# Expert weights of a Macaron block: each part loaded by three transfers of 512 columns instead of one of 1536

### What does this kernel compute?

```python
def moe(h, gate_w, w_gate, w_up, w_down):          # h: 512 columns, 64 experts, inner size 384
    p, i = top_k(softmax(h @ gate_w.T), 8)         # 8 experts per token
    p = p / p.sum(-1)
    # of each expert: at most 128 tokens, in order of token
    y = (silu(h_e @ w_gate[e].T) * (h_e @ w_up[e].T)) @ w_down[e].T
    return sum of p * y over a token's experts

x = x + 0.5 * moe(layernorm(x), ...)               # x: 2 x 4096 x 512
x = x + mixer(layernorm(x), ...)                   # projection, convolution of 4 taps, gates, projection
x = x + 0.5 * moe(layernorm(x), ...)               # the same weights again
```

### What does the change do?

Each part of an expert's weights is loaded by three transfers instead of one, each of 512 columns of all 128 partitions (256 KB in place of 768 KB; 2 KB in place of 6 KB in one partition). The three add 16 each to the same semaphore, so the waits of TensorE count 48 per round of the ring in place of 16. Buffers, order and time of the loads' release are as they were.

```diff
+        self.piece = GW
+        self.whole = 16 * (GU // GW)
+        assert GU == DN and GU % GW == 0
...
-        sp.dma_start(self.W[k][:, at:at + n], rows[:, at:at + n]).then_inc(self.landed[part][k], 16)
+        for c in range(at, at + n, self.piece):
+            sp.dma_start(self.W[k][:, c:c + self.piece], rows[:, c:c + self.piece])\
+              .then_inc(self.landed[part][k], 16)
...
-                pe.wait_ge(gate_in[k % RING], i * 16 + 16)
+                pe.wait_ge(gate_in[k % RING], (i + 1) * ring.whole)
...
-                pe.wait_ge(up_in[k % RING], i * 16 + 16)
+                pe.wait_ge(up_in[k % RING], (i + 1) * ring.whole)
...
-                pe.wait_ge(down_in[k], i * 16 + 16)
+                pe.wait_ge(down_in[k], (i + 1) * ring.whole)
```

### Where does the old version spend its time?

How to read it: one execution, slowest core, us unless ns; L and a number is a source line. 1 busy time by engine, 2 the same in 40 slices (tenths; PEclk the granted TensorE clock), 3 DMA queues, 4 the chain that set the end, 5 groups by cost and what they waited for, 6 DMA issues and landing times. The chain is left out here.

```text
span 2877.6 us, 35925 instructions
## 1 busy us (share of the span) xinstructions
PE 2648.9 (92%) x11266; PEld 1869.9 (65%) x11266; DVE 1456.5 (51%) x3275; ACT 1162.6 (40%) x1987; POOL 838.2 (29%) x1204
## 2 busy tenths in 40 slices
PE   8968999999959999999999999999998599999997
PEld 7965555555547777777777777777776455555554
DVE  6852222222256777786776877777875322222121
ACT  5631111111136566565565665665664011111111
POOL 2103455445411112111122112121112144444443
PEclk9858999999979999999999999999999599999999
DMA  7867999999821011110011110111101599999996
GB/s 237 258 194 274 337 338 334 322 341 335 247 67 44 1 48 48 46 48 34 16 48 48 46 48 16 34 48 46 48 34 35 185 301 329 324 341 327 332 313 179
DMA packets 145698, 478.47 MB, mean 166 GB/s; under 512 B 32705, under 2 KB 32961, under 8 KB 145217
## 3 DMA queue, kind: packets, MB, share of 16 engines
q1 hardware_dynamic: 102602, 368.16, 36.0%
q0 software_dynamic: 43008, 109.34, 14.4%
HBM read 401.65 MB, written 92.57 MB: 172 GB/s over the span
## 5 line engine op out<-in xcount | busy, mean ns | idle before, releaser
L1544 PE MATMUL c_chunk<-c_xt_hi,w_in_hi 128*128 128x512 f32 x1024 | 415.6, 406 | 6.3 <-ACT c_temp L1441 4.5
L1545 PE MATMUL c_chunk<-c_xt_lo,w_in_hi 128*128 128x512 f32 x1024 | 408.7, 399 | 0.0
L1546 PE MATMUL c_chunk<-c_xt_hi,w_in_lo 128*128 128x512 f32 x1024 | 407.9, 398 | 0.0
L1532 POOL TENSOR_TENSOR c_gated<-c_gated,c_silu_z 128x512 f32<-128x512 f32 x128 | 167.0, 1305 | 550.2 <-ACT c_silu_z L1456 549.8
L1232 DVE SCALAR_TENSOR_TENSOR c_temp<-c_xs,c_taps,c_temp 128x512 f32<-128x512 f32 x384 | 287.3, 748 | 41.0 <-ACT c_temp L1441 30.2
L1544 PEld LDWEIGHTS c_chunk<-c_xt_hi,w_in_hi 128*128 128x128 f32 x1024 | 195.2, 191 | 54.1 <-ACT c_temp L1441 6.9
L1546 PEld LDWEIGHTS c_chunk<-c_xt_hi,w_in_lo 128*128 128x128 f32 x1024 | 194.8, 190 | 47.8
L1545 PEld LDWEIGHTS c_chunk<-c_xt_lo,w_in_hi 128*128 128x128 f32 x1024 | 195.0, 190 | 44.3
L62 POOL TENSOR_TENSOR c_rstd<-c_mv,minus_half 128x4 f32<-128x4 f32 x32 | 40.2, 1256 | 617.8 <-DVE c_neg_mean L1291 593.6
L1586 PE MATMUL c_out<-c_w_out_hi,c_half_hi 128*128 128x512 f32 x512 | 206.9, 404 | 13.0 <-ACT c_half_hi L1377 13.0
L1587 PE MATMUL c_out<-c_w_out_lo,c_half_hi 128*128 128x512 f32 x512 | 201.9, 394 | 0.0
(11 more groups left out here) (209 smaller groups left out, 5166.4 us busy)
## 6 DMA issues: line engine op xcount, KB each, us to landing
ma_w<-moe_w SPq DMA_DIRECT2D x192, 768.0 KB, 7.1
mb_w<-moe_w SPq DMA_DIRECT2D x192, 768.0 KB, 7.2
r_x<-x SPq DMA_DIRECT2D x16, 1024.0 KB, 5.5
x<-x SPq DMA_DIRECT2D x16, 1024.0 KB, 6.7
c_x<-x SPq DMA_DIRECT2D x16, 1024.0 KB, 5.6
x<-c_x POOLq DMA_DIRECT2D x16, 1024.0 KB, 4.8
out<-c_x POOLq DMA_DIRECT2D x16, 1024.0 KB, 6.9
w_stage<-w_in SPq DMA_DIRECT2D x16, 256.0 KB, 5.6
```

The lines of the kernel that those rows point to most:

```text
L1532: pool.tensor_tensor(gated[:, m, :], gated[:, m, :], silu_z[m % 2][:, :], ALU.mult)\
L1544: pe.matmul(bank, a[0], b[0], start=start, stop=False)
L1545: pe.matmul(bank, a[0], b[1], start=False, stop=False)
L1546: return pe.matmul(bank, a[1], b[0], start=False, stop=stop)
```

### How long did it take before?

| what | value |
|---|---|
| time, median of 3 (lowest to highest) | 2874.76 us (2874.24 to 2887.97) |
| the profiled execution: its time, its span | 2879.17 us, 2877.6 us |
| TensorE busy; its mean granted clock | 2648.9 us (92%); 0.951 |
| VectorE, ScalarE, GpSimd busy | 1456.5, 1162.6, 838.2 us |
| 300 to 700 us, first experts: DMA share, GB/s | 1.00 to 1.02, 328 to 338 |
| 2350 to 2760 us, second experts: DMA share, GB/s | 0.99 to 1.01, 327 to 334 |
| weight loads: 2 x 192 of 768 KB, median to landing | 7.1 us (first), 7.2 us (second) |
| scatter-adds: 2 x 64, median to landing | 7.7 us, 7.6 us |
| gathers of x and of the table, second experts | 5.5 us, 4.8 us |

### What was predicted before the run?

The prediction took the serial scatter-adds to bound the expert rounds, 0.38 us above TensorE's floor. It counted 0.23 us of that won per expert, 128 x 0.23 = 29 us, giving 2846 us, range 2822 to 2900.

### Did it help?

New time over old: 0.9896, so faster.

| | before | after |
|---|---|---|
| time, median (lowest to highest) | 2878.28 us (2874.24 to 2887.97) | 2850.52 us (2843.72 to 2855.81) |
| ratio to before, 95% interval | | 0.9896 (0.986 to 0.9932) |
| span of the profiled execution | 2877.6 us | 2848.9 us |

A forecast was written before the change was run, and what follows sets the result against it.

The forecast's parts named there:

- That the scatter-adds bind, and TensorE's floor limits the gain: Both expert stages: serial scatter-adds, 8.88 us apart, set the round, 0.38 us above TensorE's shortest round of 8.50 us.
- The size of the room: Expert rounds: 0.38 us a round above TensorE's floor, so at most 49 us to win over 128 experts.
- A scatter-add lands up to 1.4 us earlier because each row waits behind 2 KB and not 6 KB: DMA engines: 8 rows each, about 170 ns less wait a row; half taken back for added work, more than 0.38 us left.
- Why they land sooner: Scatter-add rows on the DMA engines: each waits about 170 ns less behind a 2 KB weight packet than behind 6 KB.
- Turns between queues: DMA engines: assumed each of an engine's 8 scatter rows lets one weight packet pass, 2 KB in place of 6 KB.
- The price of shorter packets: Weight loads: some 15 ns per packet, about 30 ns more per weight row, 0.7 us of transfer work a round, off the path.
- The rival, that full engines delay scatter-adds and give 2920 us: Already full engines: the added 0.7 us delays scatters and gathers, half on the chain, 128 x 0.35; slower by over 0.5%: 0.26.

### Why was the prediction right in its sum, and where its steps were not?

**The main cause.** In the kernel before, the long rounds of the experts came from a serial chain: a scatter-add of an expert's result waits until the one before has landed. One link took 7.86 us of mean landing in mid stage and 0.87 us to the next issue, 8.73 us against the 8.50 us of TensorE's own products. Gathers are issued behind scatter-adds, so TensorE now and then waited for its rows: the median round was 8.50 us, and 11 rounds of over 9 us in each stage held almost all of the excess. Cutting the weight loads into three lets the scatter-adds land in 7.63 us on average, a link of 8.50 us. The mean round falls from 8.62 and 8.74 us in the two stages to 8.44 and 8.46 us, together 29.1 us, and the time from 2878.28 to 2850.52 us. That the chain is what bound is shown by a kernel with uncut weights in which odd experts' results go to another array, so that each scatter-add waits for the last but one: its scatter-adds landed no sooner (8.2 us in the median of the second stage), but its rounds took 8.43 us and it ran in 2843.47 us, against 2882.3 us of the kernel before beside it. Its output lacks the odd experts' share.

**That the scatter-adds bind, and TensorE's floor limits the gain: right.** The prediction read this from issues 8.88 us apart and a shortest round of 8.50 us. The kernel with two chains confirms both, though the chain holds up single rounds and not each by 0.38 us: a mean of 8.43 us is what rounds of 8.50 us give with the two short ones at a stage's end (8.07 and 3.75 us).

**The size of the room: too large.** The prediction took 0.38 us a round, 49 us, from 400 us of the second stage. The means over whole stages were 8.62 and 8.74 us, and the two kernels that lost the wait, the one with two chains and one with its uncut loads started one after another, stood at 8.43 us, so the room was 0.19 and 0.31 us, about 32 us. The first stage had less excess than the stretch that the prediction took for both, and of the 0.38 us some 0.04 us (1.7 us over 45 rounds) was not the chain itself but TensorE's clock, told below.

**A scatter-add lands up to 1.4 us earlier because each row waits behind 2 KB and not 6 KB: the direction was right, the size was not.** It was this term of the sum that was mis-sized. The mean gain was 0.23 us, and 0.16 and 0.03 us in the medians of the two stages; the late ones went, with more than 8.4 us in 22 of 104 before and in 2 of 104 after. The packets of the scatter-adds in the traces (128 rows of 2 KB, mean of the middle 52 of each stage) show why so little was left: from the first row's start to the last row's end they took 3.3 us before and 2.6 us after, 0.7 us less, but the first row started 4.2 us after the issue before and 4.6 us after the change, so more than half of it was lost ahead of the rows. The 0.23 us was enough because the link had to lose only that. The prediction counted 0.23 us a round as a share of a larger room and a larger gain; the measured 0.231 us a round (29.1 us over 126 rounds) agrees by luck.

**Why they land sooner: the prediction named only half.** It reasoned from the length of the packets alone. One transfer for each part, with the buffer gapped so that it consists of runs of 1.5 and 2 KB and with its three loads still started within 1.6 us, took 2859.06 us (ratio 0.9916 to the kernel before beside it, 0.9893 to 0.9939): shorter packets by themselves give most of the gain. But the change also makes SyncE issue nine transfers over 4.54 us of a round instead of three within 1.44 us. Uncut loads that were merely started one after another, over 6.24 us, landed the scatter-adds in 6.98 and 7.13 us and ran in 2848.97 us (ratio 0.9879, 0.9816 to 0.9942). At the end of a stage, when no weights and gathers are left, scatter-adds land in 4.8 us, so it is the traffic of the rounds that holds them back. Both ways win among the rows and not ahead of them: with the loads started one after another the rows took 2.1 and 2.4 us in the two stages and started 4.5 and 4.3 us after the issue; at the end of a stage they take 2.3 us and start after 2.2 us. Why rows pass sooner among loads that are started later is not shown. How much of the change's gain comes from each way stays open too: either is nearly enough, and TensorE's floor caps the sum.

**Turns between queues.** The Trainium skill, "DMA: Bandwidth & Descriptors", section "Queues, rings and completion order", says that each DMA engine takes turns between the queues for which it has work, a packet at a time; a packet there can hold several descriptors, while one of the profile's weight packets is one row. The runs agree in so far as shorter weight rows alone shortened the landing from 7.86 to about 7.7 us; how long a turn is, the runs do not tell.

**The price of shorter packets: too high.** The prediction took 30 ns more for each 6 KB row. From 2350 to 2750 us the hardware queue held 73.0% of 16 engines for 106.61 MB before and 77.9% for 110.05 MB after: 269 and 278 ns a row, 9 ns more. As far as TensorE's waits tell it is off the path: they name no weights in either trace.

**The rival, that full engines delay scatter-adds and give 2920 us: it did not come.** The share of the hardware queue rose by 4.9 points in that stretch while the scatter-adds became quicker. Engines that are busy throughout are not yet the limit: the two-chain kernel moved 137.09 MB in 400 us where the kernel before moved 131.75 MB.

### What carries over to other kernels?

When a serial chain of small transfers shares the DMA engines with bulk loads that have slack, look at when the bulk starts and not only at how much it is: starting the loads one after another, or cutting them shorter, cost little here and took the late landings off the chain. Compare the mean of one link with the floor of the busiest engine over the whole stage; the gain ends where they meet. Cut bulk transfers by columns, not by blocks of neighbouring partitions: these took 0.44 us a row in place of 0.27 us.

### What did the runs show that was not expected?

**Blocks of partitions are slow.** With each part loaded as 48, 48 and 32 adjacent partitions, a 6 KB row took 0.44 us of an engine against 0.27 us in transfers over all partitions, and the kernel 3299.62 us (ratio 1.1445). With four transfers of every fourth partition it took 0.26 us. The Trainium skill, "SBUF — State Buffer", section "Door 1: The DMA port swizzle", says that a transfer's bandwidth depends on how many of 16 ports its partitions reach, and that partitions 0 to 63 reach only 8 of them. The two runs agree with that: by the page's map a block of 48 reaches only some of the ports, every fourth partition all of them. That the ports are the cause was not tested apart from this.

**After a late row TensorE sometimes lost its clock.** Once, after idling 1.96 us for its rows, TensorE made the next down product in 4.44 us instead of 2.74 (timeline of before):

```profile
2511.25 0.65 PE L946 MATMUL mb_x<-ident,mb_xn 128*128 128x128 f32 x4 [1.96 <-DVE mb_xn L892]
...
2511.75 4.44 PE L991 MATMUL mb_down<-mb_w,mb_guT 128*128 128x512 f32 x6
```

The windows of that stretch (us, busy us and instructions of PE, PEld, DVE, ACT and POOL, granted clock, DMA share, GB/s) show a granted clock of 0.66 in place of 1.00:

```profile
2505.00:2511.00 6.00, 4.30 (x16) 2.31 (x14) 0.35 (x1) 0.87 (x2) 2.15 (x4) 1.00 1.03 385
2511.00:2516.00 5.00, 4.75 (x10) 2.21 (x11) 0.66 (x2) 0.60 (x1) 2.15 (x3) 0.66 0.76 219
...
2787.00:2792.00 5.00, 4.59 (x10) 2.21 (x11) 0.82 (x2) 0.60 (x1) 2.10 (x2) 0.66 0.70 193
```

In part of the stretch the clock stood at 1.2 GHz instead of 2.4 GHz. It happened twice in the second stage of before, after waits of 1.96 and 1.92 us, and not in the expert rounds of after. The first time it cost 1.7 us by the product's length, and wait and clock together made a round of 12.4 us. Waits of 2.03 and 2.05 us in the same trace were not followed by a lower clock, so what decides it is not shown.
